# LoRA rows gathered by indexed DMA, path weights turned on TensorE, and slices mixed into the second fold

**Profile.** How to read it: one execution, slowest core, us unless ns; L and a number is a source line. 1 busy time by engine, 2 the same in 40 slices (tenths; PEclk the granted TensorE clock), 3 DMA queues, 4 the chain that set the end, 5 groups by cost and what they waited for, 6 DMA issues and landing times.

```text
span 466.5 us, 6169 instructions
## 1 busy us (share of the span) xinstructions
PE 445.2 (95%) x1958; PEld 350.3 (75%) x1958; DVE 298.9 (64%) x393; ACT 252.5 (54%) x471; POOL 147.6 (32%) x301
## 2 busy tenths in 40 slices
PE   8999978999898999999999899999989999999992
PEld 7877756788777868777888677788777778878881
DVE  5794999968998385666155766505666741464454
ACT  6644645399875575444761644584164458324331
POOL 2002294021850002631006562101655110186424
PEclk9998989899999999999999999999999999999998
DMA  8480444525564210000003400000330000022002
GB/s 277 180 315 21 147 149 180 197 74 193 167 220 148 84 75 18 0 1 1 1 0 113 158 0 0 0 0 0 135 135 0 0 0 0 1 86 94 1 0 90
DMA packets 11702, 38.04 MB, mean 82 GB/s; under 512 B 1562, under 2 KB 1562, under 8 KB 10660
## 3 DMA queue, kind: packets, MB, share of 16 engines
q1 hardware_dynamic: 11252, 34.67, 21.1%
q10 hardware_dynamic: 432, 3.15, 1.9%
HBM read 33.61 MB, written 4.19 MB: 81 GB/s over the span
## 4 chain that ended last, share of the span: by engine, by line
issue 50%; POOL 19%; PE 17%; DVE 9%; ACT 4%; POOLq 1%; DVEq 0%; ACTq 0%
PE bank L1005 8%; PE bank L1018 6%; POOL root L426 4%; POOL raw L447 3%; DVE bias L787 2%; DVE z_l L781 2%; DVE h_l L781 2%; POOL raw L453 1%; POOL raw L406 1%; POOL var L424 1%; POOL work L411 1%; POOL var L429 1%; POOL corr L425 1%; PE bank L1181 1%; POOL var L428 1%
## 5 line engine op out<-in xcount | busy, mean ns | idle before, releaser
L1005 PE MATMUL bank<-stage_h,z_h 128*128 128x512 f32 x192 | 78.4, 408 | 0.0
L1005 PE MATMUL bank<-stage_h,z_l 128*128 128x512 f32 x192 | 75.5, 393 | 0.0
L1005 PE MATMUL bank<-stage_l,z_h 128*128 128x512 f32 x192 | 75.2, 392 | 0.0
L926 DVE SCALAR_TENSOR_TENSOR work<-bank,rstd,bias 128x512 f32<-128x512 f32 x48 | 36.0, 751 | 53.6 <-PE bank L1005 47.8
L424 POOL TENSOR_TENSOR var<-sumsq,eps_sum 128x2 f32<-128x2 f32 (+1 forms) x33 | 7.8, 237 | 194.8 <-ACT bank L673 194.8
L673 ACT ACTIVATE bank<-work 128x512 f32<-128x512 f32 x64 | 38.4, 599 | 56.4 <-DVE work L922 29.2
L664 ACT ACTIVATE z_h<-bank 128x512 fp32r<-128x512 f32 x48 | 28.6, 596 | 61.5 <-PE bank L1181 61.5
L1005 PE MATMUL bank<-x_h,mb_h 128*128 128x512 f32 x128 | 50.8, 397 | 0.0
L1005 PE MATMUL bank<-x_h,mb_l 128*128 128x512 f32 x128 | 49.9, 390 | 0.0
L1005 PE MATMUL bank<-x_l,mb_h 128*128 128x512 f32 x128 | 49.9, 389 | 0.0
L932 DVE TENSOR_TENSOR z_l<-bank,z_h 128x512 fp32r<-128x512 f32 x48 | 33.1, 691 | 21.5 <-ACT z_h L664 21.5
(11 more groups left out here) (179 smaller groups left out, 994.2 us busy)
## 6 DMA issues: line engine op xcount, KB each, us to landing
raw<-in_ent SPq DMA_DIRECT2D x24, 512.0 KB, 3.6
work<-in_ent SPq DMA_DIRECT2D x8, 512.0 KB, 3.7
raw<-in_xr SPq DMA_DIRECT2D x4, 1024.0 KB, 4.8
out<-raw SPq DMA_DIRECT2D x16, 256.0 KB, 2.4
raw<-in_path SPq DMA_DIRECT2D x6, 512.0 KB, 3.8
amp<-in_xt ACTq DMA_DIRECT2D x3, 1024.0 KB, 4.9
fold<-in_ap SPq DMA_DIRECT2D x8, 256.0 KB, 5.3
amp<-in_wc SPq DMA_DIRECT2D x4, 256.0 KB, 4.8
```

The lines of the kernel that those rows point to most:

```text
L926: nc.vector.scalar_tensor_tensor(work[:, i, :], bank[i][:, :], rstd[:, n - NT:n - NT + 1], bias[:, st, :], ALU.mult, ALU.add).then_inc(v_d ...
L1005: last = nc.tensor.matmul(dst, a, b, start=n == 0, stop=n == len(passes) - 1)
```

**Timings so far.**

| what | value |
|---|---|
| median of 3 runs | 468.73 us (467.54 to 468.86) |
| span of the profiled execution | 466.5 us |
| PE busy | 445.2 us (95%) |
| DVE / ACT / POOL busy | 298.9 / 252.5 / 147.6 us |
| DVE busy in 60-80 us, in 120-140 us | 19.93 and 19.89 of 20 us |
| PE busy in 60-80 us, in 120-140 us | 16.48 and 17.73 of 20 us |
| PE busy in 240-300 us, inside the loop | 58.73 of 60 us |
| GpSimd's path multiply, 128x1024 (L406) | 6 in one group, mean 2842 ns |
| ScalarE on one stage tile | 0.58 sum, 0.20 mean, 0.72 centring, 0.73 high part |
| VectorE on one stage tile | 0.75 bias, 0.75 low part |

**Computes.**

```python
# x: (4, 512, 512); idx: (4,) in 0..6
h = x @ W.T + scale[idx] * ((x @ A[idx].T) @ Bm[idx].T)      # rank 16, 8 adapters
amp = sigmoid(h @ amp_w + amp_b)
ph = tanh(h @ ph_w + ph_b) * pi
h = (cos(ph) + sin(ph)) * amp
for l in range(2):
    ent = (h @ ent_w[l] + ent_b[l]) @ ent_pw[l] + ent_pb[l]  # 512 -> 2048 -> 512
    h = layernorm(h + ent) * ln3_g[l] + ln3_b[l]
    t = einsum('bsd,pdf->pbsf', h, path_w[l]) + path_b[l]    # two paths
    mod = cos(phase[l]) + sin(phase[l])
    h = layernorm(h + sum_p(t * mod)) * ln4_g[l] + ln4_b[l]
out = x + h
```

**Modification.** The phase and path-bias vectors come in as columns, so `mod` is a column of 128 rows and no matmul spreads it. The path weights are stored transposed: ScalarE scales the first path's rows, VectorE adds the second's, GpSimd adds only the 128x128 identity, and TensorE turns the result (32 transposes) into banks 6 and 7. Both paths' loads now lie in the second layer's fold. The pools of adapter rows are written to memory, each sequence's rows are copied there by an index read by SyncE, and a stack of 48 rows, zero-padded to 128, is loaded per sequence; the picking matmuls and their copies go. All eight LoRA products follow fold steps 5 to 12 of the first layer. The first four slice products follow steps 1, 4, 7 and 10 of the second layer's fold, which uses banks 0 to 3; the last four follow the fold, with the four bias matmuls between them. A stage tile is centred and scaled in one ScalarE pass.

```diff
-PATH_LOAD = ((6, 9, 11, 13), (3, 6, 8, 11))
-PATH_TILE = ((8, 11, 13, 15), (5, 7, 10, 13))
+PATH_LOAD = ((1, 2, 3, 4), (11, 12, 13, 14))
...
+        LORA_STEP = {5: 1, 6: 2, 7: 3, 8: 4, 9: 5, 10: 6, 11: 7, 12: 8}
+        X_STEP = {13: 0, 14: 1, 15: 2, 16: 3}
+        SLICE_STEP = {1: 0, 4: 1, 7: 2, 10: 3}
+        TURN_STEP = {5: 0, 8: 1, 11: 2, 14: 3}
+        PATH_STEP = {3: 0, 4: 1, 5: 2, 6: 3, 12: 4, 13: 5, 14: 6, 15: 7}
...
+            def load_stack(bb):
+                q_rows = q_pick[bass.ds(bb, 1)].rearrange("o h r c -> (o h r) c")
+                a_rows = a_pick[bass.ds(bb, 1)].rearrange("o h r c -> (o h r) c")
+                sp.dma_start(q_stack[0:2 * RANK, :].bitcast(F32), q_rows).then_inc(stack_in, 16)
+                sp.dma_start(q_stack[2 * RANK:3 * RANK, :].bitcast(F32), q_rows[0:RANK]).then_inc(stack_in, 16)
+                sp.dma_start(a_stack[0:RANK, :].bitcast(F32), a_rows[0:RANK]).then_inc(stack_in, 16)
+                sp.dma_start(a_stack[RANK:3 * RANK, :].bitcast(F32), a_rows).then_inc(stack_in, 16)
...
+                if g == 2 * RING - 1:
+                    sp.wait_ge(q_lo, 2)
+                    sp.dma_start(q_pool[0], q_h.bitcast(F32)).then_inc(pooled, 16)
+                    sp.dma_start(q_pool[1], q_l.bitcast(F32)).then_inc(pooled, 16)
+                    sp.wait_ge(a_split, 2)
+                    sp.dma_start(a_pool[0], am_h.bitcast(F32)).then_inc(pooled, 16)
+                    sp.dma_start(a_pool[1], am_l.bitcast(F32)).then_inc(pooled, 16)
+                    sp.wait_ge(small_in, 32)
+                    sp.wait_ge(pooled, 64)
+                    for bb in range(B):
+                        v = sp.value_load(idx_i[0:1, bb:bb + 1], min_val=0, max_val=NADAPT - 1)
+                        for pool_rows, pick in ((q_pool, q_pick), (a_pool, a_pick)):
+                            sp.dma_start(pick[bb], pool_rows.rearrange("h (a r) c -> a h r c", a=NADAPT)[
+                                bass.ds(v, 1)].rearrange("o h r c -> (o h) r c")).then_inc(picked, 16)
+                    sp.wait_ge(const_done, 5)
+                    sp.wait_ge(picked, 2 * B * 16)
+                    load_stack(0)
             def batch(b, with_next):
+                if with_next:
+                    sp.wait_ge(l_mm, b * NSLICE + NSLICE)
+                    load_stack(b + 1)
...
-                pool.wait_ge(mod_in, 2 * (l + 1))
-                for k in range(KT):
-                    u = PATH_U[l] + k
-                    g = at["P", l, k]
-                    slot = raw_slot[g % RING].rearrange("p (a b) -> p a b", a=2)
-                    pool.wait_ge(raw_in[g % RING], raw_value(g))
-                    own.inc(nc.gpsimd.tensor_tensor(slot, slot, mod[:, :, :], ALU.mult), pool)
-                    if u >= 2:
-                        pool.wait_ge(stage_done, u - 1)
-                    elif u == 0:
-                        pool.wait_ge(llo, KT)
-                    own.inc(nc.gpsimd.tensor_tensor(tile[u % 2], slot[:, 0, :], slot[:, 1, :], ALU.add), pool)
-                    diagonal = tile[u % 2][:, k * P:(k + 1) * P]
-                    nc.gpsimd.tensor_tensor(diagonal, diagonal, ident[:, :], ALU.add).then_inc(scaled, 1)
-            pool.wait_ge(acc_done, L * FT)
-            nc.gpsimd.memset(ones, 1.0).then_inc(ones_done, 1)
+                for m in range(KT):
+                    u = l * KT + m
+                    nc.gpsimd.tensor_scalar(bias[:, 2 * l + 1, m * P:(m + 1) * P], ident[:, :], path_c[:, u:u + 1],
+                                            None, ALU.mult).then_inc(path_b_set, 1)
+            for l in range(L):
+                for j in range(KT):
+                    pool.wait_ge(path_mixed, l * KT + j + 1)
+                    diagonal = path_t[:, j, j * P:(j + 1) * P]
+                    nc.gpsimd.tensor_tensor(diagonal, diagonal, ident[:, :], ALU.add).then_inc(path_ready, 1)
...
+            def path_scale(l, j):
+                g = at["P", l, j]
+                act.wait_ge(mod_done, 1)
+                act.wait_ge(raw_in[g % RING], raw_value(g))
+                first = raw_slot[g % RING][:, 0:D]
+                nc.scalar.activation(first, first, ACT.Copy,
+                                     scale=trig_col[:, 0, 2 * l * KT + j:2 * l * KT + j + 1]).then_inc(path_scaled, 1)
...
-                nc.scalar.activation(tile[u % 2], tile[u % 2], ACT.Identity, bias=mean).then_inc(centred, 1)
-                act.wait_ge(centred, u + 1)
-                nc.scalar.activation(stage_h[:, st, k, :], tile[u % 2], ACT.Copy,
-                                     scale=1.0 if gain is None else gain).then_inc(stage_hi, 1)
-            def path_tile(l, k):
-                act.wait_ge(scaled, l * KT + k + 1)
-                stage_sum(PATH_U[l] + k, tile[k % 2])
-                stage_high(PATH_U[l] + k, 2 * l + 1, k)
-            def ent_sum(l, k):
-                if k == 0:
-                    act.wait_ge(step_done, (l + 1) * FT)
-                act.wait_ge(stage_done, ENT_U[l] + k - 1)
-                stage_sum(ENT_U[l] + k, bank[KT + k][:, :])
-            def ent_tile_high(l, k):
-                stage_high(ENT_U[l] + k, 2 * l, k)
-            def stack_a(bb, source):
-                act.wait_ge(a_mm, bb + 1)
-                for rows in STACK:
-                    nc.scalar.activation(a_stack[rows, :], source[STACK[0], :], ACT.Copy).then_inc(a_stacked, 1)
+                if (st, k) == (STAGES - 1, 0):
+                    act.wait_ge(pooled, 64)
+                nc.scalar.activation(stage_h[:, st, k, :], tile[u % 2], ACT.Identity,
+                                     bias=mean).then_inc(stage_hi, 1)
+            def stage_tile(st, k):
+                stage_sum(st, k)
+                stage_high(st, k)
...
+            for k in range(RING):
+                if k in PATH_LOAD[0]:
+                    path_scale(0, PATH_LOAD[0].index(k))
+                ent_split(1, k)
...
+            stage_tile(3, 0)
+            stage_tile(3, 1)
+            turn_sin(0, 0, gates)
+            stage_tile(3, 2)
+            turn_sin(0, 1, gates)
+            stage_tile(3, 3)
+            turn_sin(0, 2, gates)
+            turn_sin(0, 3, gates)
+            nc.scalar.activation(unread[:, :], half_pi[:, :], ACT.Sigmoid)
...
+            stage_sum(2, 0)
+            stage_sum(2, 1)
+            stage_high(2, 0)
+            stage_high(2, 1)
+            first_gate(KT, turn)
+            stage_tile(2, 2)
+            bias_row_sum(0)
             h_high(0, 0, gates)
-            gate(0, KT + 1, turn)
-            ent_sum(1, 3)
-            ent_tile_high(1, 3)
+            first_gate(KT + 1, turn)
+            stage_tile(2, 3)
+            bias_row_sum(1)
             h_high(0, 1, gates)
             act.wait_ge(acc_done, L * FT)
-            gate(0, KT + 2, turn)
-            gate(0, KT + 3, turn)
+            first_gate(KT + 2, turn)
+            bias_row_sum(2)
             h_high(0, 2, gates)
+            first_gate(KT + 3, turn)
             h_high(0, 3, gates)
-            for n in range(STAGES):
-                bias_row_sum(n)
+            bias_row_sum(3)
...
+            def path_mix(l, j):
+                g = at["P", l, j]
+                c = (2 * l + 1) * KT + j
+                slot = raw_slot[g % RING]
+                dve.wait_ge(path_scaled, l * KT + j + 1)
+                if l and j == 0:
+                    dve.wait_ge(path_mm, KT)
+                nc.vector.scalar_tensor_tensor(path_t[:, j, :], slot[:, D:2 * D], trig_col[:, 0, c:c + 1],
+                                               slot[:, 0:D], ALU.mult, ALU.add).then_inc(path_mixed, 1)
...
-            def select_a(bb, dst):
-                pe.wait_ge(select_done, bb + 1)
-                nc.tensor.matmul(dst[STACK[0], :], pick_a_high, am_h[:, :], start=True, stop=False)
-                nc.tensor.matmul(dst[STACK[0], :], pick_a_low, am_l[:, :], start=False,
-                                 stop=True).then_inc(a_mm, 1)
-            def select_q(bb, half, dst):
-                c = slice((1 - half) * D, (2 - half) * D)
-                nc.tensor.matmul(dst[STACK[0], :], pick_q_high, q_h[:, c], start=True, stop=False)
-                nc.tensor.matmul(dst[STACK[0], :], pick_q_low, q_l[:, c], start=False,
-                                 stop=True).then_inc(q_sel_mm, 1)
...
+                k, half = lora_tile(c)
                 if c == 1:
-                    pe.wait_ge(a_stacked, 2 * bb + 2)
-                    pe.wait_ge(q_stacked, 2 * bb + 2)
-                nc.tensor.matmul(dst, a_stack[rows, k * P:(k + 1) * P], q_stack[rows, :], start=True,
+                    pe.wait_ge(stack_in, 64 * (bb + 1))
+                nc.tensor.matmul(dst, a_stack[:, k * P:(k + 1) * P], q_stack[:, half], start=True,
                                  stop=True).then_inc(l_mm, 1)
-            pe.wait_ge(rows_done, 1)
+            def path_turn(n):
+                st, k = (1, n) if n < KT else (3, n - KT)
+                if k == 0:
```

(249 more changed lines are left out.)

226 lines of the change are left out of this document (75 added, 151 removed).

**Effect.** The edit cost 1.0% of the run time.

The changed kernel takes 473.48 us (five runs, 471.15 to 475.16) against 468.73 us (now five runs, 467.54 to 469.82): a ratio of 1.0103, 95% interval 1.0073 to 1.0134. It is about 1% slower, outside the range of 455 to 470 us. The profiled execution has a span of 471.7 us against 466.5.

A forecast was written before the change was run, and what follows sets the result against it. TensorE was taken to bound the kernel, 95% busy over the span. Terms of -14 (fold), +10 (behind it), +3.5 (first stack) and -4 (loop) summed to about -5 us, forecasting 463.5 us, range 455 to 470.

The forecast's parts named there:

- the price of the gather: Ahead of the first LoRA product: three transfers in a row, each up to 3.6 us, TensorE waiting 3 to 4 us.
- strongest way to the other side: At the gather: slow index reads and copies, late ninth ring load, TensorE idle over 10 us, 472 us in all.
- the slower side: Whole kernel: slower than before by over 0.3%, chance 0.15.
- The fold without waits: In the fold: about 8 us of idle and 5 us of slow clock could go, ending near 142 us, not 155.87.
- The tail: Behind the fold: 22 us plus 3 us of slow clock against 15 us before, about 10 us back.
- The loop: Inside the loop: six picking matmuls fewer per sequence, 0.22 us each, over three sequences, saving 4.0 us.
- the 3.5: Term of the sum for TensorE's wait for the first stack, 3 to 4 us, clock included.

**Why the prediction was wrong.**

**The main cause.** Ahead of the first LoRA product stands a chain of transfers, the gather: the adapter's rows are written to memory, copied there by an index, and loaded as the zero-padded stack. It stood in the weights' load queue and took 27 us (35.6 to 62.8), not the few that were estimated. TensorE stood still for 12.24 us, then ran at the lower of its two clock levels, 1.2 GHz, until 68.47 us (granted clock 0.50 over 62.8 to 68.4 us, 0.43 us from pass to pass against 0.23), which cost 2.7 us more. With other rows, ready on chip, loaded in place of the first sequence's gather, and the later sequences' part moved behind the weight loads, the kernel took 456.8 us in place of 473.5: faster than the 468.7 of before. So the change is slower because of this chain, and everything else in it together is a gain of about 12 us.

**The step that failed: the price of the gather.** The prediction counted pool writes, index reads, copies and stack loads as three transfers in a row of up to 3.6 us each plus issue time, and let TensorE wait 3 to 4 us, clock included. It measured 12.2 + 2.7 us at the first product, and taking it away brought the loop's start 18.0 us forward. What it left out is program order: the queue reads all four sequences' indices, at 2.7 us each with their copies, and waits for all eight copies before the one stack that is needed. Pool writes took 5.4 us, reads and issues 10.2, the wait for the last copy 8.1, the stack load 3.4. With one index read ahead of the stack and the other three behind the weight loads, the copies landed 5.4 us after the last issue, TensorE waited 1.54 us, and the kernel took 460.9 us. For that kernel the 3 to 4 us would have been enough.

The prediction did name this chain as its strongest way to the other side, with TensorE idle over 10 us and 472 us in all, and gave the slower side too small a chance (0.15). Its time came out, its picture only in part: it expected a late weight load, the ninth, to be what TensorE waits for, and the wait ended with the stack, two microseconds before that load was there. Freeing the load queue alone did not help either: with the gather issued by GpSimd the weights came on time, but TensorE waited 16.93 us for the stack, and the kernel took 475.7 us.

**The fold without waits: a floor that was not reached.** The prediction let the fold end near 142 us in place of 155.9, since GpSimd's long multiplies go and with them VectorE's lateness. It ended at 168.1. The waits and slow passes that the trace after shows add up to 26.9 us: 12.2 and 2.7 for the stack, 2.3 at later LoRA products, 1.3 at two ring steps, 6.8 and 1.6 of slow clock at the first slice product. Without them 168.1 would be 141.2, so by this subtraction the sum of work was right. That the old waits go does not mean that no new ones come. Eight LoRA tiles on eight steps in a row put ScalarE and VectorE behind each other, 4.14 us a step where TensorE needs 2.97, so the lead that the loaded weights had on TensorE is used up, and TensorE waits at the first slice. Weights that were there in time did not shorten that wait: with the gather issued by GpSimd it was 6.78 us. Moving ScalarE's part of the LoRA tile one step later, on top of the one index, made a step 3.00 us and that wait 2.63 in place of 5.59, and the kernel took 453.0 us against 460.9 (0.966 and 0.984 of the kernel before on the same chip). What causes the last 2.6 us is open; the path loads, which come in there, were not tried apart.

**The tail: half the size, and mostly by another wait.** Behind the fold the prediction added up 22 us and 3 of slow clock against 15.2 before, 10 us back, with the last slices waiting on ScalarE's single order of stage tiles, gates and bias sums. It is 19.9 us (168.1 to 188.0), 4.7 us back, and another 1.6 us of slow passes behind it fall into the loop. The slices waited on ScalarE only once, for 1.06 us. The larger wait, 3.91 us, comes behind the last slice, at the first stage product, for VectorE's low part of the last slice's result. From the last slice's end to the first stage ScalarE and VectorE took 4.9 us, not much more than the 4.3 of before; but before, 3.59 us of bias matmuls ran meanwhile, and now six of the eight stand between the slices, and TensorE stands idle. In every other version of the changed kernel this wait is as long, 3.85 to 3.93 us. Moving the bias matmuls back was not tried.

**The loop: right side, a third of the size.** The prediction took 4.0 us from the loop for eighteen picking matmuls. It is 11.8 us. The missing part is the row count, which the prediction passed over: a 48-row product alone among products on 128 rows costs 0.39 us more than one on 128. Putting the 48 rows back into the changed kernel made it 482.4 us, 9.0 us slower, 8.7 of it in the loop. The zero padding, which looks like wasted work, is the larger part of the loop's gain; what is left is 3.1 us, or 4.7 without the slow passes that the tail's wait brings in, near the forecast 4.0, though no run tried the picking products by themselves. The Trainium skill speaks of a single product: its page "TensorE: Matmul & The Clock Gate", in "Why this matters for your kernels", says "K=32 single mm = same time as K=128". This case's trace agrees for the length that the profile gives a product, 0.50 us on 48 rows and 0.48 on 128; the price lies in the change from 128 rows to 48 and back, since two 48-row products in a row cost the same 0.40 us as one.

The sum by measured terms, on the spans: -14.6 for the fold's end without waits (155.9 to 141.2), +26.9 for the new waits, +4.7 for the tail, -11.8 in the loop, together +5.2 us, which is 471.7 against 466.5. The prediction had -14, +3.5, +10 and -4, together -4.5. The term that turned the sign is the 3.5.

**What to carry to other kernels.**

A short DMA chain is priced link by link in program order: every read, issue and landing ahead of the first wait counts, also those that serve later work, and what only later iterations need belongs behind the queue's urgent loads. When two engines share each step of a ring, add up the whole exchange between them and compare it with the step of the engine they feed; here ScalarE's busy share of under a half hid it, and moving one part a step later removed it. Work that covers an exchange between other engines, as the bias matmuls did here, leaves a wait where it is moved away. Where small contractions stand alone between full ones, try zero padding to the full row count, or put them side by side.

**What was not expected of the hardware.**

- A 48-row product between 128-row ones costs 0.39 us more than a zero-padded 128-row one, shown by the distance from product to product (3.82 against 3.43 us) and by 9.0 us in the time. Two 48-row products in a row cost 0.40 us more together, so the price is paid for the change of rows.
- One index read on the queue and the two copies that use it take 2.7 to 2.9 us of issue time. Eight such copies, 768 KB in all, let the stack wait 8.1 us after the last issue; two copies landed in 5.4 us. Why they land so late is open. The Trainium skill's page "DMA: Bandwidth & Descriptors", in "Anatomy of one DMA — SWDGE (gpsimd) path", gives a DMA issued by GpSimd a fixed cost of about 2.0 us. Issued from GpSimd here, the copies of one pool had a median of 2.5 us, near it, those of the other 3.9, and yet the stack load there waited 13.25 us for the last copy.
